# Attention values weighted with the probabilities as stationary operand, head by head

## The edit

Before, the values are the stationary operand (128 keys x 32) and the probabilities move (512 queries); four heads fill the four groups of 32 output rows, the sums of the probabilities come from matmuls with ones, and the output has features on the partitions. After, a 128x128 block of probabilities (keys x queries) is stationary and one head's values move: 66 columns (low half, high half, ones) with the high probabilities and the last 34 of them with the low ones. The output has queries on the partitions and one column of sums; VectorE adds the two value parts, divides, and the result is split into halves that TensorE turns by products with the identity. Tiles of transposed scores are taken head by head, and the lags are 21 and 4 slots. Renamings and semaphore counts that follow from this are cut.

```diff
-T_LAG = 19
-AV_LAG = 2
+T_LAG = 21
+AV_LAG = 4
+VW = 2 * DH + 2
+TURN_LAG = 4
 NSLOT = TILES + T_LAG + AV_LAG + 1
...
+def weigh_slot(h):
+
+    return 4 * h + 3 + T_LAG + AV_LAG
+
+
+def turn_slot(gp):
+
+    return weigh_slot(HG * gp + HG - 1) + TURN_LAG
+
+
...
+        for gp in range(GROUPS - 1):
+            if slot == turn_slot(gp):
+                s += [("turn_hi", gp), ("turn_lo", gp)]
+    for i in ("turn", "o") if last else ("v", "turn", "o", "q", "k"):
+        if i == "turn":
+            s += [("turn_hi", GROUPS - 1), ("turn_lo", GROUPS - 1)]
+        else:
+            for g in range(4):
+                (s if g < 2 else t).append((i, g))
...
-        v_hi = sb("v_hi", [P, 4, D], F16)
-        v_lo = sb("v_lo", [P, 4, D], F16)
-        ones16 = sb("ones16", [P, DH], F16)
+        v_one = sb("v_one", [P, 4, NH, VW], F16)
-        rz = sb("rz", [P, S])
-        o32 = sb("o32", [P, S])
+        rz = sb("rz", [P, 2, 4])
+        o_nat = sb("o_nat", [P, 2, 4, P])
+        on_hi = sb("on_hi", [P, 4, P], F16)
+        on_lo = sb("on_lo", [P, 4, P], F16)
-        ps_o = ctx.enter_context(nc.psum_tensor("ps_o", [P, S], F32))
-        ps_z = ctx.enter_context(nc.psum_tensor("ps_z", [P, S], F32))
+        ps_av = ctx.enter_context(nc.psum_tensor("ps_av", [P, 2, S], F32))
...
-                nc.gpsimd.memset(ones16[:], 1.0).then_inc(presets, 1)
+                nc.gpsimd.memset(v_one[:, :, :, 2 * DH:VW], 1.0).then_inc(presets, 1)
...
                 def transposed(b, n, last):
-                    gp, kb, r = n // 16, (n % 16) // 4, n % 4
+                    h, kb = n // 4, n % 4
                     if n % 16 == 0:
-                        wait_emptied(pe, b, ("row", gp), last)
+                        wait_emptied(pe, b, ("row", n // 16), last)
                     ps = open_bank(pe, b, ("t", n), last)
-                    h = HG * gp + r
                     nc.tensor.matmul(ps, ks[0:KROWS, h, kb * P:(kb + 1) * P], qs[0:KROWS, h, :],
                                      start=True, stop=True).then_inc(is_filled(b, ("t", n), last), 1)
 
-                def weigh(b, kbi):
-
-                    gp, kb = kbi // 4, kbi % 4
-                    pe.wait_ge(p_lo_done, (2 * 16) * b + 2 * kbi + 2)
-                    if kb == 0 and not (isinstance(b, int) and b == 0 and gp == 0):
-                        pe.wait_ge(o_emptied, GROUPS * b + gp)
-                        pe.wait_ge(z_emptied, (GROUPS + 1) * b + gp)
-                    par = kbi % 2
-                    for term in range(5):
-                        for r in range(HG):
-                            h = HG * gp + r
-                            cols = slice(DH * h, DH * h + DH)
-                            rows32 = slice(DH * r, DH * r + DH)
-                            weight = (v_hi[:, kb, cols], v_lo[:, kb, cols], ones16[:], v_hi[:, kb, cols], ones16[:])[term]
-                            moving = (p_hi if term < 3 else p_lo)[:, par, r, :]
-                            out = (ps_z if term in (2, 4) else ps_o)[rows32, :]
-                            mm = nc.tensor.matmul(out, weight, moving, start=(kb == 0 and term in (0, 2)),
-                                                  stop=(kb == 3 and term >= 3))
+                def weigh(b, h):
+
+                    bank, before = h % 2, av_uses(b, h)
+                    pe.wait_ge(p_lo_done, (2 * NH) * b + 2 * h + 2)
+                    if not (isinstance(b, int) and b == 0 and h < 2):
+                        pe.wait_ge(av_emptied[bank], before)
+                    for qb in range(4):
+                        out = ps_av[:, bank, qb * VW:(qb + 1) * VW]
+                        cols = slice(qb * P, (qb + 1) * P)
+                        for kb in range(4):
+                            nc.tensor.matmul(out, p_hi[:, h % 2, kb, cols], v_one[:, kb, h, :],
+                                             start=(kb == 0), stop=False)
+                            mm = nc.tensor.matmul(out[:, DH:VW], p_lo[:, h % 2, kb, cols], v_one[:, kb, h, DH:VW],
+                                                  start=False, stop=(kb == 3))
                     mm.then_inc(av_done, 1)
+
+                def turn(b, gp, last):
+                    for part, src in enumerate((on_hi, on_lo)):
+                        key = (("turn_hi", "turn_lo")[part], gp)
+                        pe.wait_ge((on_hi_done, on_done)[part], GROUPS * b + gp + 1)
+                        ps = open_bank(pe, b, key, last)
+                        for qb in range(4):
+                            mm = nc.tensor.matmul(ps[:, qb * P:(qb + 1) * P], src[:, qb, :], t["ident16"][:],
+                                                  start=True, stop=True)
+                        mm.then_inc(is_filled(b, key, last), 1)
 
                 def sum_squares(n):
                     pe.wait_ge(sumsq_ready, n + 1)
-                    pe.wait_ge(z_emptied, (GROUPS + 1) * n + GROUPS)
-                    nc.tensor.matmul(ps_z[:], t["ones"][:], sumsq[:], start=True, stop=True).then_inc(sumsq_done, 1)
+                    pe.wait_ge(av_emptied[0], 9 * n + 8)
+                    nc.tensor.matmul(ps_av[:, 0, :], t["ones"][:], sumsq[:], start=True, stop=True)\
+                        .then_inc(sumsq_done, 1)
 
...
                 def boundary(b, at, last):
                     if not last:
                         pe.wait_ge(a_done, b + 2)
-                        project(b, "v", at)
-                    pe.wait_ge(o_done, GROUPS * b + GROUPS)
+                        project(b, "v", at, groups=(0, 1, 2))
+                    turn(b, GROUPS - 1, last)
+                    if not last:
+                        project(b, "v", at, groups=(3,))
+                    for key in ("turn_hi", "turn_lo"):
+                        wait_emptied(pe, b, (key, GROUPS - 1), last)
                     project(b, "o", at if last else at + 2, last)
                     if not last:
                         project(b, "q", at + 4)
...
                 def project_high(b, name, gg):
                     ps = wait_filled(act, b, (name, gg))
-                    dst = v_hi[:, gg, :] if name == "v" else halves[:, 0 if name == "q" else 2, gg, :]
+                    if name == "v":
+                        dst = v_one[:, gg, :, DH:2 * DH]
+                        ps = ps.rearrange("p (h d) -> p h d", h=NH)
+                    else:
+                        dst = halves[:, 0 if name == "q" else 2, gg, :]
                     nc.scalar.activation(dst, ps, ACT.Copy, scale=1.0 / W_SCALE).then_inc(proj_hi, 1)
...
-                def o_high(b, gp):
-                    act.wait_ge(o_emptied, GROUPS * b + gp + 1)
-                    nc.scalar.activation(o_hi[:, gp, :], o32[:], ACT.Copy).then_inc(o_hi_done, 1)
+                    nc.scalar.activation(p_hi[:, h % 2, two, :], prob[:, two, :], ACT.Copy).then_inc(p_hi_done, 1)
+
+                def o_high(b, gp, last):
+                    for h in (HG * gp + 2, HG * gp + 3):
+                        act.wait_ge(av_emptied[h % 2], av_uses(b, h) + 1)
+                    if gp >= 1:
+                        wait_filled(act, b, ("turn_hi", gp - 1), last)
+                    elif not (isinstance(b, int) and b == 0):
+                        wait_filled(act, b - 1, ("turn_hi", GROUPS - 1))
+                    nc.scalar.activation(on_hi[:], o_nat[:, gp % 2, :, :], ACT.Copy).then_inc(on_hi_done, 1)
+
+                def turned_high(b, gp, last):
+                    ps = wait_filled(act, b, ("turn_hi", gp), last)
+                    nc.scalar.activation(o_hi[:, gp, :], ps, ACT.Copy)\
+                        .then_inc(is_emptied(b, ("turn_hi", gp), last), 1)
 
...
-                def invert_sums(b, gp, half):
-                    cols = slice(half * S // 2, (half + 1) * S // 2)
-                    if half == 0:
-                        dve.wait_ge(av_done, 16 * b + 4 * gp + 4)
-                    nc.vector.reciprocal(rz[:, cols], ps_z[:, cols]).then_inc((rz_part, z_emptied)[half], 1)
-
-                def normalise(b, gp):
-                    dve.wait_ge(rz_part, GROUPS * b + gp + 1)
-                    dve.wait_ge(z_emptied, (GROUPS + 1) * b + gp + 1)
-                    if not (isinstance(b, int) and b == 0 and gp == 0):
-                        dve.wait_ge(o_hi_done, GROUPS * b + gp)
-                    nc.vector.tensor_tensor(o32[:], ps_o[:], rz[:], ALU.mult).then_inc(o_emptied, 1)
-
-                def o_low(b, gp):
-                    dve.wait_ge(o_hi_done, GROUPS * b + gp + 1)
-                    nc.vector.tensor_tensor(o_lo[:, gp, :], o32[:], o_hi[:, gp, :], ALU.subtract).then_inc(o_done, 1)
+                def normalise(b, h):
+
+                    bank, gp, r = h % 2, h // HG, h % HG
+                    ps = ps_av[:, bank, 0:4 * VW].rearrange("p (q c) -> p q c", q=4)
+                    first = (2 * NH) * b + 2 * h
+                    dve.wait_ge(av_done, NH * b + h + 1)
```

(123 more changed lines are left out.)

## The computation

```python
def _rmsnorm(x):
    return x * jax.lax.rsqrt(jnp.mean(x * x, axis=-1, keepdims=True) + EPS)

def _ada_rmsnorm(x, t, gamma_w, beta_w):
    gamma = (t @ gamma_w.T)[:, None, :]
    beta = (t @ beta_w.T)[:, None, :]
    return gamma * _rmsnorm(x) + beta

def _attention(x, W_q, W_k, W_v, W_o):        # 16 heads of 32, 512 positions
    ...
    q = split(x @ W_q.T)
    k = split(x @ W_k.T)
    v = split(x @ W_v.T)
    attn = jax.nn.softmax(scale * jnp.einsum('bnqd,bnkd->bnqk', q, k), axis=-1)
    o = jnp.einsum('bnqk,bnkd->bnqd', attn, v)
    o = o.transpose(0, 2, 1, 3).reshape(b, l, dm)
    return o @ W_o.T

def _swiglu(x, gate_w, hidden_w, out_w, out_b):
    return jax.nn.silu(x @ gate_w.T) * (x @ hidden_w.T) @ out_w.T + out_b

x = _L0_cond_ref(x, cond_256, ...)   # norm, 512 -> 2 x 2048 -> 512 feed-forward with quantised down weights
x = _L1_cond_ref(x, cond_256, ...)   # adapter with weights made from the condition
x = _L2_cond_ref(x, cond_256, ...)   # layer norm
a_alpha = (t @ attn_alpha_w.T)[:, None, :]
x = x + a_alpha * _attention(_ada_rmsnorm(x, t, attn_gamma_w, attn_beta_w), W_q, W_k, W_v, W_o)
f_alpha = (t @ ffn_alpha_w.T)[:, None, :]
return x + f_alpha * _swiglu(_ada_rmsnorm(x, t, ffn_gamma_w, ffn_beta_w), gate_w, hidden_w, out_w, out_b)
```

## Where the time went without the edit

| what | value |
|---|---|
| time, median of 3 runs | 3214.72 us (3213.42 to 3217.46) |
| the profiled execution | 3214.26 us, span 3212.2 us |
| TensorE matmuls (PE) busy | 2817.8 us, 88% |
| VectorE (DVE) busy | 1893.9 us, 59% |
| ScalarE (ACT) busy | 1324.3 us, 41% |
| GpSimd (POOL) busy | 667.2 us, 21% |
| mean granted TensorE clock | 0.942 |

### Profiler output for the unedited kernel

How to read it: one execution, slowest core, us unless ns; L and a number is a source line. 1 busy time by engine, 2 the same in 40 slices (tenths; PEclk the granted TensorE clock), 3 DMA queues, 4 the chain that set the end, 5 groups by cost and what they waited for, 6 DMA issues and landing times. The chain is left out here.

```text
span 3212.2 us, 43650 instructions
## 1 busy us (share of the span) xinstructions
PE 2817.8 (88%) x16116; PEld 1270.7 (40%) x16146; DVE 1893.9 (59%) x2255; ACT 1324.3 (41%) x1770; POOL 667.2 (21%) x323
## 2 busy tenths in 40 slices
PE   7799999999974566799999989989989989999989
PEld 4344444444431212344344434434334334334334
DVE  4668777776864245366466467466456556556542
ACT  3233332333322136346336436436526525625621
POOL 0300000000000035134124214305304404403400
PEclk9899999999986656899999999999999999999989
DMA  4544434444454310322432242252252252142222
GB/s 171 164 152 157 157 121 160 157 130 147 146 162 148 88 49 1 101 90 73 121 110 73 98 133 68 90 139 73 86 145 73 73 152 79 60 138 80 69 83 91
DMA packets 181424, 353.92 MB, mean 110 GB/s; under 512 B 46576, under 2 KB 104048, under 8 KB 174960
## 3 DMA queue, kind: packets, MB, share of 16 engines
q1 hardware_dynamic: 181232, 351.41, 35.2%
HBM read 280.05 MB, written 54.53 MB: 104 GB/s over the span
## 5 line engine op out<-in xcount | busy, mean ns | idle before, releaser
L1386 PE MATMUL ps_f<-f_hi,wring 128*128 128x512 f16 x2048 | 661.3, 384 | 38.9 <-DVE f_lo L1796 24.1
L1287 POOL TENSOR_TENSOR split_p<-prob,split_p 128x1024 f16<-128x1024 f32 x256 | 546.4, 2135 | 705.0 <-ACT split_p L1538 705.0
L1725 DVE TENSOR_REDUCE q_max<-ps_s 128x1 f32<-128x512 f32 x512 | 346.7, 681 | 194.9 <-PE ps_s L1394 193.3
L1529 ACT ACTIVATE prob<-ps_t 128x512 f32<-128x512 f32 x512 | 300.2, 593 | 291.0 <-PE ps_t L1411 286.6
L432 PE MATMUL ps_u<-h_hi,up_hi 128*128 128x512 f16 x1024 | 392.4, 383 | 10.5 <-DVE h_lo L646 10.5
L1386 PE MATMUL ps_f<-f_lo,wring 128*128 128x512 f16 x1024 | 392.6, 383 | 0.0
L433 PE MATMUL ps_u<-h_lo,up_hi 128*128 128x512 f16 x1024 | 392.3, 383 | 0.0
L434 PE MATMUL ps_u<-h_hi,up_lo 128*128 128x512 f16 x1024 | 391.6, 382 | 0.0
L1386 PE MATMUL ps_f<-g_hi,wring 128*128 128x512 f16 x1024 | 325.4, 379 | 0.0
L1386 PEld LDWEIGHTS ps_f<-f_hi,wring 128*128 128x128 f16 x2048 | 201.5, 98 | 306.0 <-issue 41.7
L585 ACT ACTIVATE gelu<-ps_u 128x512 f32<-128x512 f32 x128 | 76.3, 596 | 562.9 <-PE ps_u L434 562.9
(11 more groups left out here) (207 smaller groups left out, 4384.3 us busy)
## 6 DMA issues: line engine op xcount, KB each, us to landing
ring<-in_hyper SPq DMA_DIRECT2D x128, 512.0 KB, 4.2
wring<-split_gh SPq DMA_DIRECT2D x128, 512.0 KB, 3.3
wring<-split_attn SPq DMA_DIRECT2D x64, 512.0 KB, 4.2
wring<-split_out SPq DMA_DIRECT2D x64, 512.0 KB, 3.9
qs<-split_p SPq DMA_DIRECT2D x96, 128.0 KB, 4.4
ks<-split_p SPq DMA_DIRECT2D x96, 128.0 KB, 2.8
x_next<-in_x SPq DMA_DIRECT2D x8, 1024.0 KB, 6.8
ring<-in_up SPq DMA_DIRECT2D x16, 512.0 KB, 4.2
```

The source lines that it names most:

```text
L1287: nc.gpsimd.tensor_tensor(p_lo[:, kbi % 2, two, :], prob[:, two, :], p_hi[:, kbi % 2, two, :], ALU.subtract).then_inc(p_lo_done, 1)
L1386: mm = nc.tensor.matmul(ps_f[:, bank, :], lo if term == 2 else hi, r_lo if term == 1 else r_hi, start=(q == 0), stop=(q == count - 1))
L1529: nc.scalar.activation(prob[:, r, :], ps, ACT.Exp, scale=SCORE_SCALE)\
L1725: nc.vector.tensor_reduce(q_max[:, gp % 2, qb, r:r + 1], ps, AX.X, ALU.max)\
```

## Expected

The prediction took TensorE, busy 230 of 250 us in steady batches, as the bound. From 3214.7 us it took 22 us of net issue time and 50 us of waits, giving 3143 us, range 3090 to 3200.

## Measured

The edit saved 1.8% of the run time.

The changed kernel takes 3157.14 us (median of 4 runs, 3155.17 to 3162.11), the kernel before 3214.07 us: ratio 0.9824, 95% interval 0.9809 to 0.984, so 57 us less. The prediction was 3143 us with a range of 3090 to 3200. The gain is clear of its interval but under 2%; by a line of 2% it counts as "same", to which the prediction gave 0.05, and not as "faster", to which it gave 0.86.

What follows compares the result with a forecast made beforehand.

Steps and rivals of the forecast that it cites:

- Weight loads hide behind short matmuls: In the weighting, new 128x128 weights need not show: 66 columns take 28 ns, 34 about 26, 16 pairs about 0.87 us.
- The saving of 0.3 us: Weighting per head falls from about 1.2 to about 0.87 us, 34 us over the 112 heads of batches 1 to 7.
- the net of -22 us: TensorE issue time: 34 us saved in weighting, less 12 us added by turns over 28 groups.
- The rival: In weighting, loads show, 1.7 us per head: about 3283 us if waits move, 3233 if they return; slower got 0.09.
- Less issue time, less time, one for one: In steady batches TensorE bounds the time, 230 of 250 us busy, so its issue savings count fully; VectorE counts nothing.
- Two thirds of the waits come back: Before weighting (53 us) and output projection (21.5 us), longer lags and the turn's placement return 50 us of TensorE waits.
- The turn's price: Turning by the identity adds 8 matmuls of 128 columns, 0.43 us per group, 12 us over 28 groups.

## Afterwards

### Why the prediction was nearly right

**The cause of the 57 us.** Two things of like size were changed at once. The first is the schedule: two more slots between scores and transposed scores and two more between probabilities and weighting, and at the boundary the attention output finished before the value projections. The old form with these alone took 3182.37 us, 29.5 less than the kernel before measured beside it (3211.91). The second is the form. The changed kernel's 3157.14 us are another 25 us less, and in batches 1 to 7 that is less TensorE work: 23.0 us less busy and 3.9 us more idle than the old form with that schedule. Over the whole change these batches gained 35.0 us: the old form with lags and order gained 14.7 there, of which the lags alone 3.0, and the form gave the other 20.3. The form needs the lags: without them, form and boundary order gained 5.0 us there, the waits for GpSimd before weighting rose from 53.4 to 68.0 us over the span, and they swallowed the shorter weighting.

**Weight loads hide behind short matmuls: right.** A weight load puts the stationary operand into TensorE. The prediction took a pair of matmuls, 66 and 34 columns, each with its own 128x128 weights, at 54 ns, from matmuls of 16 columns in layer 0. Measured: 32 starts of a head lie over 0.86 us, or 28 ns from one to the next, and a weighting takes 0.89 us where it took 1.19. Before, four matmuls of 128x32 weights stood side by side in 0.22 us; after, the same 0.22 us hold eight. The saving of 0.3 us in 112 weightings, 34 us, was the forecast and is what the rows give. So is the net of -22 us, with 12 us for the turns (the products with the identity that put the output's features back on the partitions): at nearly equal granted clock, old form and changed kernel with the same schedule, TensorE's busy time differs by 23.0 us. The rival, in which loads show and a pair costs 108 ns, did not happen.

The Trainium skill, page "TensorE: Matmul & The Clock Gate", section "Back-to-back issue gap", gives, for a matmul of N columns at 2.4 GHz, an isolated gap of N/2.4 + 2.5 ns and a floor near 25 ns up to 64 columns. This case's trace agrees: 217 ns from start to start for 512 columns, the mean over a row of such matmuls, and 28 ns on average for 66 and 34. The same section gives 131 ns per matmul of 512 columns as the sustained spacing; here 217 ns are measured, and the measurement decides.

**Less issue time, less time, one for one: nearly so for this change, by half beyond it.** The prediction called TensorE the bound, since it is busy 230 of 250 us, and counted its saved time in full; of VectorE's work, 146 us in 250, it said that it counted nothing. Between the old form with the new schedule and the changed kernel 23.0 us less busy cost 3.9 us of new idle time. But with the products of the low probabilities left out as well, TensorE was busy 43 us less in batches 1 to 7 and the time fell by 21 us. Idle time rose by 22 us, 15 of them in waits for VectorE's row maxima. VectorE, busy some 60% of that stretch, still stops TensorE where its work comes in a lump.

**Two thirds of the waits come back: too much.** The prediction's sum took back 50 us of 75, the waits for GpSimd's low halves and those before the output projection. These two indeed fell by 69 us over the span. But other waits took their place. In batches 1 to 7 the kernel before has

```profile
PE ps_o L1430 <- POOL split_p L1287: 20.5, 32, 1.0
PE ps_s L1333 <- DVE o_lo L1757: 19.6, 7, 6.3
...
PE ps_o L1430 <- DVE o L1753: 9.9, 7, 1.5
```

which are 50.0 us for GpSimd, for the low output half and for VectorE's normalisation (each line: total, times, longest). They fell to 0.8 us, and TensorE's idle time by only 18.9. The rest was taken up by new waits, the largest the turn's, in the changed kernel's batches 1 to 6:

```profile
PE ps_s L1455 <- DVE sq L1742: 13.9, 6, 2.3
```

**The turn's price was its place, not its 8 matmuls: missed.** The prediction priced a turn at 0.43 us of matmuls. The first turn of each batch lies in slot 44, in the ring of score banks right behind the last preparation step, whose bank VectorE frees only after a scaling of 2.3 us. TensorE stands still for 2.3 us in each of six batches, and in five of them its clock is then halved. The longest such stretch of the changed kernel (windows of 2 us; TensorE's busy time comes first, the granted clock is the third number from the end):

```profile
1688.00:1690.00 2.00, 1.72 (x41) 1.47 (x39) 2.00 (x4) 1.24 (x2) 1.50 (x2) 1.00 0.01 2
1690.00:1692.00 2.00, 0.01 (x1) 0.00 (x0) 2.00 (x2) 0.60 (x1) 0.96 (x1) 0.91 0.00 0
1692.00:1694.00 2.00, 1.67 (x7) 0.86 (x8) 1.80 (x5) 0.00 (x0) 0.00 (x0) 0.50 0.00 0
1694.00:1696.00 2.00, 2.00 (x6) 0.76 (x5) 1.99 (x5) 0.60 (x1) 0.00 (x0) 0.50 0.00 0
1696.00:1698.00 2.00, 2.00 (x6) 0.75 (x5) 0.98 (x2) 0.00 (x0) 0.00 (x0) 0.50 0.00 0
1698.00:1700.00 2.00, 2.00 (x10) 0.84 (x9) 0.78 (x2) 1.31 (x2) 0.00 (x0) 0.88 0.00 0
```

The window from 1690 us holds almost no matmul; from 1692 to 1698 us the clock is 0.50, the lower level of 1.2 GHz, with TensorE busy nearly all the while and starting 6 or 7 matmuls in 2 us against 10 in the last window. In four other batches the stretch at half clock was shorter, 3 to 4 us, as here:

```profile
1443.00:1445.00 2.00, 0.00 (x0) 0.00 (x0) 2.00 (x1) 0.40 (x1) 0.71 (x1) 1.00 0.00 0
1445.00:1447.00 2.00, 1.92 (x10) 0.93 (x11) 1.79 (x5) 0.00 (x0) 0.00 (x0) 0.72 0.00 0
1447.00:1449.00 2.00, 2.00 (x6) 0.59 (x5) 1.97 (x7) 0.60 (x1) 0.00 (x0) 0.50 0.00 0
1449.00:1451.00 2.00, 2.00 (x10) 0.92 (x9) 1.01 (x3) 0.82 (x2) 0.00 (x0) 0.93 0.00 0
```

And in one the same stop, from 2434.8 to 2437.1 us, left the clock at 1.00:

```profile
2434.00:2436.00 2.00, 0.63 (x14) 0.38 (x9) 2.00 (x3) 0.73 (x2) 1.86 (x1) 1.00 0.00 0
2436.00:2438.00 2.00, 0.77 (x7) 0.53 (x8) 1.80 (x3) 0.00 (x0) 0.00 (x0) 1.00 0.00 0
```

Together these five stretches lose 10 us of clock (the sum of 1 minus the granted clock over time). With the last preparation step moved from slot 44 to slot 46 the kernel took 3146.61 us, 10.5 less (8 by the ratios to the kernel before), and the clock lost in batches 1 to 7 was 21.8 us where the changed kernel has 30.7. TensorE's idle time stayed at 119 us and its busy time fell by 10.8: what the better place gave back was clock, and the waits themselves came back elsewhere. Moving the turn instead, from slot 44 to 46, made it 24 us slower: VectorE came late to the turn's low half and to the row maxima behind it, TensorE stood still for up to 3.3 us, and the clock lost was 43.5 us.

**The sum.** The forecast was -22 us of issue and -50 of waits; measured are -57, so it promised some 14 us too much, and the gain, forecast above 2%, came out at 1.8%. In batches 1 to 7 the fall of busy time was 15.6 us and of idle time 18.9; the first batch, where TensorE has no feed-forward work to fill in, gave 20.4, and the old form got 18.7 of these from the schedule alone. The prediction had no term for what the change does to the clock, and there it costs: from 18.3 us of clock lost in the kernel before to 30.7. Some 10 us of that loss lie behind the turn. But the old form with the new schedule, which has no turn, lost 30.2 us as well, all within some 55 us of a boundary, and with the lags alone 17.1; so the new boundary order costs clock in the old form, and why it does stays open. Of the 14 us the misplaced turn accounts for 8 to 10.5; the rest is not divided further by these runs.

### What to carry to other kernels

A new operation in an in-order program is priced by its own matmuls and by what it waits for in the slot where it stands: look which engine frees its buffer, what long operation that engine has in the same slot, and whether moving it brings it right behind something just issued. Then look at the granted clock behind the stop: here that was the part of the price that a better place gave back. A shorter matmul sequence pays only when the data are there: in the same stretch the new form with the new boundary order but the old lags gained 5.0 us, the old form with the new lags 3.0, and the whole change 35.0. When a profile shows a wait behind a long reciprocal, try the order of the programs first: here it returned 13 us without touching the reciprocals.

### What the runs showed of the hardware

- Full 128x128 weights with 34 to 66 moving columns go at 28 ns per matmul, new weights each time; a load's record lasts 0.10 us, yet it does not set the spacing.
- Six stops of 2.3 us were followed by 3 to 4 us at half clock in four cases, by some 6 us in one, and by none in one. In the run with the preparation moved, stops of 0.65, 0.94 and 1.22 us in the same part of the batch left the clock at 1.00.
